# A wait for the quad behind, in front of the third gather of each attention quad

**Profile.** One profiled execution on the slowest core, in us unless ns is written; L12 is line 12 of the kernel. 1 busy time (PEld: TensorE's weight loads), 2 busy tenths in 40 slices (PEclk: granted clock), 3 DMA queues, 4 the chain that ended last, 5 costly groups with the idle time before them and its releaser, 6 DMA issues. The chain is left out here.

```text
span 5710.9 us, 68837 instructions
## 1 busy us (share of the span) xinstructions
PE 4279.5 (75%) x19341; PEld 3357.6 (59%) x19341; DVE 3823.5 (67%) x8689; ACT 1619.2 (28%) x3857; POOL 3386.3 (59%) x3109
## 2 busy tenths in 40 slices
PE   4566666467777678887987888789788888878886
PEld 4454454354444566665885666578666667756664
DVE  6644444355555569997535999853599985679997
ACT  3333333220000332222343222234322223422221
POOL 2488888607777367774136777503677760067774
PEclk9888888679999888998998999999899989989988
DMA  4477777716666677777026777712677772067776
GB/s 155 99 121 121 119 122 123 136 58 206 209 205 199 155 238 235 239 238 182 20 76 208 240 236 239 178 44 76 192 239 238 236 187 70 15 213 232 236 233 153
DMA packets 508434, 959.75 MB, mean 168 GB/s; under 512 B 85845, under 2 KB 298019, under 8 KB 507250
## 3 DMA queue, kind: packets, MB, share of 16 engines
q0 software_dynamic: 224512, 549.90, 39.7%
q1 hardware_dynamic: 283426, 404.92, 22.0%
q10 hardware_dynamic: 128, 0.52, 0.0%
HBM read 718.56 MB, written 236.50 MB: 167 GB/s over the span
## 5 line engine op out<-in xcount | busy, mean ns | idle before, releaser
L1445 POOL DMA_INDIRECT L2a_rows<-kv_rows,typed_index x960 | 963.4, 1004 | 292.6 <-issue 292.6
L1750 PE MATMUL L2a_sums<-L2a_weighted,L2a_hot 128*128 128x264 f32 x2784 | 789.3, 429 | 224.8 <-DVE L2a_weighted L1600 182.9
L865 POOL DMA_INDIRECT sum_rows<-L0s_rows,L0s_row_of x464 | 740.7, 1596 | 154.1 <-issue 124.4
L1750 PEld LDWEIGHTS L2a_sums<-L2a_weighted,L2a_hot 128*128 128x128 f32 x2784 | 551.5, 208 | 370.1 <-DVE L2a_weighted L1600 210.5
L1739 PE MATMUL L2a_query<-x,L2a_turned 128*128 x2784 | 723.2, 406 | 48.3 <-ACT L2a_turned L1694 28.2
L1739 PEld LDWEIGHTS L2a_query<-x,L2a_turned 128*128 128x128 f32 x2784 | 564.0, 206 | 149.1 <-issue 55.3
L1270 POOL DMA_INDIRECT L1s_rows<-rows,index x464 | 459.0, 989 | 302.5 <-ACTq L87 161.4
L1445 POOL DMA_INDIRECT L3a_rows<-feature_rows,index x464 | 483.3, 1042 | 155.1 <-issue 155.1
L1000 PE MATMUL L0s_message<-features,L0s_share 128*128 x928 | 318.9, 503 | 299.8 <-ACT L0s_share L965 299.8
L1445 POOL DMA_INDIRECT hold<-kv_rows,typed_index x432 | 436.7, 1011 | 176.5 <-issue 176.5
L2274 POOL TENSOR_SCALAR L2d_here<-hold,mask 128x256 f32<-128x256 f32 x200 | 187.1, 954 | 595.2 <-PE L2d_flips L2483 299.5
(11 more groups left out here) (415 smaller groups left out, 8410.5 us busy)
## 6 DMA issues: line engine op xcount, KB each, us to landing
code_rows<-L1s_code SPq DMA_DIRECT2D x116, 512.0 KB, 3.2
L3a_code<-code_rows SPq DMA_DIRECT2D x116, 512.0 KB, 4.1
L0s_wide<-source_rows SPq DMA_DIRECT2D x116, 256.0 KB, 3.9
L2a_turn<-turned_rows SPq DMA_DIRECT2D x87, 256.0 KB, 4.4
L2a_pens<-mask_rows SPq DMA_DIRECT2D x87, 256.0 KB
L2a_hot<-hot_rows SPq DMA_DIRECT2D x87, 256.0 KB, 3.6
kv_rows<-L2d_key_rows SPq DMA_DIRECT2D x50, 384.0 KB, 2.6
kv_rows<-L2d_value_rows SPq DMA_DIRECT2D x150, 128.0 KB, 2.4
```

What stands on the lines that cost most here:

```text
L865: pool.indirect_dma_start(c.sum_rows[u], bass.IndirectOffsetOnAxis(ap=row_of[:, 4 * n + u:4 * n + u + 1], axis=0), rows[n % ring][:, u, :] ...
L1445: pool.indirect_dma_start(rows[n % ring][:, u, :], None, table, bass.IndirectOffsetOnAxis(ap=index_of[:, t:t + 1], axis=0)).then_inc(lande ...
L1750: last = pe.matmul(sums[(m * WP + j) % held][:, :], hot[quad % 2][:, j % 2 * 2 + k, :], weighted[:, 2 * j + k, :], start=k == 0, stop=k == 1)
```

**Starting point.**

| | before |
|---|---|
| median of 3 (lowest to highest) | 5712.54 us (5705.39 to 5719.05) |
| profiled execution: own time | 5712.53 us |
| its span in the profile | 5710.9 us |
| TensorE busy | 4279.5 us, 75% |
| VectorE busy | 3823.5 us, 67% |
| GpSimd busy | 3386.3 us, 59% |
| ScalarE busy | 1619.2 us, 28% |
| software DMA queue (q0): moved, share of 16 engines' span | 549.90 MB, 39.7% |
| hardware DMA queue (q1): the same | 404.92 MB, 22.0% |

**Task.**

```python
for l in range(L):                       # L2: three layers
    q_dst = Q[dst]
    kt = _typed_transform(K[src], W_E[l], edge_type)
    scores = jnp.sum(q_dst * kt, axis=-1) / scale
    scores = scores * mu[l].T[edge_type]
    m = jax.ops.segment_max(scores, dst, num_segments=N)
    e = jnp.exp(scores - m[dst])
    s = jax.ops.segment_sum(e, dst, num_segments=N)
    w = e / (s[dst] + 1e-10)
    agg = jax.ops.segment_sum(V[src] * w[..., None], dst, num_segments=N)
...
# L3
h_src = h[src]
alpha = jnp.einsum('ehd,hd->eh', h_src, a_src) + jnp.einsum('ehd,hd->eh', h_dst, a_dst)
...
out = jax.ops.segment_sum(h_src * attn[..., None], dst, num_segments=n)
```

**Change tried.** From the second quad of each stage on, GpSimd waits, ahead of the quad's third gather, until all four gathers of the quad behind have landed.

```diff
                 wait(pool, weighted_ready, n - ring + 1)
                 for u in range(4):
                     t = n * 4 + u
+                    if u == 2 and n:
+                        pool.wait_ge(landed[(n - 1) % ring], 64 * ((n - 1) // ring + 1))
                     pool.indirect_dma_start(rows[n % ring][:, u, :], None, table,
                                             bass.IndirectOffsetOnAxis(ap=index_of[:, t:t + 1], axis=0)
                                             ).then_inc(landed[n % ring], 16)
```

**Effect.** The edit cost 3.4% of the run time.

| | before | after |
|---|---|---|
| median of 8 runs each (lowest to highest) | 5710.32 us (5700.82 to 5719.69) | 5906.47 us (5901.02 to 5916.69) |
| span of the profiled execution | 5710.9 us | 5899.9 us |

The ratio is 1.0345, with a 95% interval of 1.0333 to 1.0356: the change makes the kernel 196 us slower. The prediction was 5,850 us, 5,755 to 5,980.

The account below looks back on a forecast made before the run. The prediction took GpSimd's issuing of gathers to bound the four attention stages. With no work removed, 460 third gathers each 0.3 us late add 138 us to the 5710.32 us before, giving 5,850 us, range 5,755 to 5,980.

Parts of the forecast that it names:

- a delay on GpSimd reaches the end: Attention stages: GpSimd sets the pace, never waiting for a free buffer, 5.24 us a quad, so its lost time reaches the end.
- the third gather meets the landing: Third gather of a quad: unhindered it starts after 3.78 us, landing takes 4.0 in the median, so most quads wait.
- How much per quad: Quads with the new wait: the third gather starts about 0.3 us late, 460 x 0.3 = 138 us.
- The landing: Gathers in the attention stages: estimated to land 3.8 us after issue with two or three in flight.
- The room: Between a quad's last gather and the next quad's third: 3 x 1.26 = 3.78 us when unhindered.
- From the landing to the start: GpSimd's held third gather: 0.1 us to wake plus part of the 0.3 us between gathers.
- dearer case: Third gathers: all of the 0.3 us follows the wait and landing stays at 4.0; 0.6 us a quad, 280 us.
- The way to a faster kernel: Gathers: if a full queue stretches them, a shorter one returns 93 us; 5,630 us if waits are free; chance of faster 0.07.

**Why the prediction was right, and where its terms were off.**

**The cause.** GpSimd issues one gather after the other without ever waiting for a buffer, and it is what the attention stages run at. The wait takes about half a microsecond from it in the mean quad: the gap ahead of the third gather grew by 236 us over 460 quads. It is the loss of GpSimd's time that costs, not the waiting as such: with a memset of 0.70 us on GpSimd in place of the wait, which opens a gap of 0.86 us ahead of that gather (0.82 with the wait, in the mean) and waits for no landing, the kernel took 5984.4 us, as against 5906.5 with the wait and 5712.6 before. With the same wait put on the quad two behind, which has nearly always landed (10 gaps of 460 were held), it took 5710.0 us, the time of before. Nor did fewer gathers in flight make the transfers slow: the median landing went from 4.0 to 3.9 us, and with the wait moved ahead of the second gather to 3.6. So the main cause of the 196 us is that GpSimd stands still until rows have landed that it doesn't need.

**That a delay on GpSimd reaches the end.** The prediction said that GpSimd sets the pace of these stages, so that what it loses is lost to the kernel. It read this from the gathers' idle time, which held nothing but 0.3 us gaps, and from VectorE's waits for rows although it was nine tenths busy. It held. The gathers went from 78 to 71 in the same 100 us while VectorE's busy share fell from 93% to 85%.

**That the third gather meets the landing.** The prediction set the 3.78 us from the last gather of a quad to the third gather of the next against a landing some 4 us after the issue, and said that the wait binds on most quads. It held GpSimd in 270 of 460, and moving the wait shows how near the two times are. Ahead of the fourth gather it costs 38 us (5749.0 us) and holds 67 gathers; ahead of the third 196 us and 270; ahead of the second 734 us (6444.9 us) and all 460.

**How much per quad: the term that was too small.** The prediction estimated that the third gather starts 0.3 us late, which is 138 us over 460 quads. The gap ahead of it grew by 0.51 us on average (from 0.31 to 0.82 us), which is 236 us. In the trace of the changed kernel the terms of this sum are:

- The landing. The prediction put it at 3.8 us after the issue, from the middle of all gathers (4.0 us before, and 3.9 after). But the wait is for the last landing of a quad, and that comes 4.17 us after the start of the quad's last gather in the mean of the 416 quads whose landings the trace has: 0.37 us more.
- The room. The third gather would start 3.78 us after that one only if each gather took its usual 0.95 us. Some take up to 2.0 us, and in the mean it would have started 4.01 us after: 0.23 us less delay.
- From the landing to the start. The prediction allowed some 0.3 us; it is 0.26 us in the gathers that were held.
- The average itself. These three give 4.17 + 0.26 - 4.01 = 0.42 us, and on the same quads the gap grew by 0.53. Time is lost on late landings and not won back on early ones: the 270 gathers that were held were held by 0.87 us each, and the other 190 lost next to nothing.

So the delay was too small by the landing and by an average taken before the early landings were cut off, and the misjudged room hid a part of that. The prediction's own dearer case, 0.6 us a quad and 280 us, was nearer to the 236 us than the 138 us that it chose.

**What came back, and was not in the sum.** 236 us of added gaps made the span only 189 us longer. Before, the transfers fell far behind at the end of each stage: the four stages' last gathers landed 14.7, 13.2, 13.8 and 15.7 us after their issue, and with the waits 5.1, 5.2, 5.1 and 4.7 us after it. What follows the last gather of a stage is 12, 8, 8 and 9 us shorter, 36 us in all. With the waits in the last 16 quads alone the kernel took 5727.7 us: there the waits lengthen the gathering by 59 us and 40 us come back. The prediction missed both the size of the delay and this return, and the two misses run against each other: that 5,850 us came within 57 us of the measured 5,906.5 is in part luck.

**The way to a faster kernel.** The prediction held open that a full queue stretches the gathers, by 50 ns each, and that a shorter one gives 93 us back. In L3 the mean fell from 1042 to 1009 ns, which is 15 us, and in L2 it rose (1004 to 1010 and 1011 to 1026 ns), 13 us more. The sum is 3 us. With the wait ahead of the second gather, where the queue is shortest, the gathers' busy time fell by 20 us, not 93. That rival fell.

**The landing beside the Trainium skill.** The Trainium skill, page "DMA: Bandwidth & Descriptors", section "Anatomy of one DMA — SWDGE (gpsimd) path", puts most of a small DMA's time down to a fixed part of about 2 us, chiefly until the write is confirmed, and the rest to the bytes. The trace agrees that the size hardly matters here: an L3 gather of 1,056 bytes a row lands in 3.8 us in the median, and an L2 gather of 2,048 bytes a row in 3.9 to 4.0. By the page's formula, an estimate, an L2 gather of 262,144 bytes would take 2.6 us; the trace has 3.9 us from the start of the issue, of which 0.95 are GpSimd's own, and the measurement decides. How the 3.9 us divide into a fixed part and one for the bytes was not measured.

**What to carry to other kernels.**

An engine that only issues transfers can be the pace of a stage while its busy share says 77%: look whether it ever waits for a buffer, and if not, any wait put on it must be satisfied with room to spare. The price of a wait on a landing is the mean of what the late landings exceed the room by, taken over the landings that are really waited for, and not the median landing less the room; here one gather's room (1.26 us) moved the cost from 38 to 196 to 734 us. To learn whether a wait costs by being there or by what it waits for, keep it and point it at something long done.

**What the runs showed of the hardware that was not expected.**

- The 0.30 us between two gathers on GpSimd is not time in which the engine can do nothing else. A memset of 0.17 us fits into it, and the next gather starts 0.32 us after the last one's end as if it weren't there. After a memset the next gather starts 0.16 us later, be the memset 0.17 or 0.70 us long.
- A gather that is held by a landing starts 0.26 us after it, in every held third gather whose landing the trace has. VectorE starts 0.10 us after the same landing in the stretch shown (2417.49 for 2417.39 us).
- The last landing of a quad is later than the middle of all landings: a median of 4.16 us after the start of the quad's last gather, as against 3.9 us over all gathers.
- At the end of a stage the transfers can be 13 to 16 us behind while GpSimd goes on issuing at its usual pace; a wait that limits how far it runs ahead brings that to about 5 us without making the kernel faster.
